# Idle TensorE products moved in a four-stage hybrid model, and VectorE's output ahead of its residual in the attention

## What was changed

In `front` the idle products before the first transposes become 8, 8 and 6 calls instead of 8, 20 and 10. New ones of 512 fp16 columns stand before the two products that need `a` (12) and behind them (4). In the scan, new ones of 256 columns stand ahead of the projections of tile 1 (8 and 3). In the attention, new ones stand behind `project_out` in the periods of steps 30 to 33 (4, 14, 4 and 8). VectorE's `output` and `residual` change places in its list.

```diff
@@ front
+            def hold_clock(times):
+                for _ in range(times):
+                    nc.tensor.matmul(DT[:, :], xT[:, 0, 0:P], xT[:, 0, 0:512], start=True, stop=True)
...
             keep_busy(8)
             pe.wait_ge(x_in[0][TILES // G - 1], 16)
-            keep_busy(20)
+            keep_busy(8)
             pe.wait_ge(rows.var_ready, 1)
-            keep_busy(10)
+            keep_busy(6)
...
+            pe.wait_ge(neg_ready, 1)
+            hold_clock(12)
             pe.wait_ge(a_ready, 1)
             av = a[:, :, :].rearrange("p t h -> p (t h)")
             nc.tensor.matmul(CU[:, P:2 * P], c.upto[:, :], av, start=True, stop=True)
             nc.tensor.matmul(CU[:, 2 * P:3 * P], c.ones[:, :], av, start=True, stop=True).then_inc(sums_done, 1)
+            hold_clock(4)
@@ ssm_scan
+            def hold_clock(times):
+                def work():
+                    for _ in range(times):
+                        nc.tensor.matmul(GB[:, 0:256], c.wph[:, 0:P], c.wph[:, 0:256], start=True, stop=True)
+                return work
...
-                         (once(K - 2, slots_transpose), 0), (project(ZB, 0, (zg_ready,), z_proj), 2), (y_transpose, 0),
-                         (once(K - 1, slots_bias), 0), (once(K - 1, keep_busy(3)), 0),
+                         (once(K - 2, slots_transpose), 0), (once(1, hold_clock(8)), 2), (project(ZB, 0, (zg_ready,), z_proj), 2), (y_transpose, 0),
+                         (once(K - 1, slots_bias), 0), (once(K - 1, keep_busy(3)), 0), (once(1, hold_clock(3)), 2),
@@ linear_attention
+            def hold_clock(r, q):
+                times = {STEPS - 4: 4, STEPS - 3: 14, STEPS - 2: 4, STEPS - 1: 8}
+                if isinstance(r, int) and 2 * r + q in times:
+                    pe.wait_ge(qk_ready, STEPS)
+                    for _ in range(times[2 * r + q]):
+                        nc.tensor.matmul(QB[:, 0:2 * P], c.seh[:, 0:P], c.seh[:, 0:2 * P], start=True, stop=True)
...
-            periods(pe, ((o_transpose, -2), (add_up(0), 1), (project_out, -2), (add_up(1), 1), (x_transpose, 4),
+            periods(pe, ((o_transpose, -2), (add_up(0), 1), (project_out, -2), (hold_clock, -2), (add_up(1), 1), (x_transpose, 4),
...
-                          (reciprocal, -1), (residual, -2), (output, -1), (stats, -2)), STEPS, unroll=4)
+                          (reciprocal, -1), (output, -1), (residual, -2), (stats, -2)), STEPS, unroll=4)
```

## What the kernel has to compute

```python
# x: (2, 2048, 128) float32
x = x + ssm(layernorm(x))                # rmsnorm, input projection, convolution of 4 taps, scan over time, gate, output projection
x = x + soft_moe(layernorm(x))           # 16 experts of 64 slots
x = x + linear_attention(layernorm(x))   # 16 heads of 8, below
x = x + soft_moe(layernorm(x))           # the same weights again

def linear_attention_step(carry, qkv):   # q, k = elu(.) + 1
    kv_sum, k_sum = carry
    q_i, k_i, v_i = qkv
    kv_sum = kv_sum + einsum('bhd,bhe->bhde', k_i, v_i)
    k_sum = k_sum + k_i
    num = einsum('bhd,bhde->bhe', q_i, kv_sum)
    den = sum(q_i * k_sum, axis=-1, keepdims=True)
    return (kv_sum, k_sum), num / (den + EPS)
# the outputs then go through one product, out @ Wo.T
```

## The kernel as it stood

| | |
|---|---|
| median of 3 runs | 891.25 us (890.0 to 891.33) |
| profiled execution, its own time | 891.81 us |
| span of the profile | 890.1 us |
| TensorE (PE) busy | 824.4 us, 93% |
| VectorE (DVE) busy | 643.0 us, 72% |
| ScalarE (ACT) busy | 624.0 us, 70% |
| GpSimd (POOL) busy | 420.6 us, 47% |
| mean granted TensorE clock | 0.981 |

### One profiled run, no edit

How to read it: one execution, slowest core, us unless ns; L and a number is a source line. 1 busy time by engine, 2 the same in 40 slices (tenths; PEclk the granted TensorE clock), 3 DMA queues, 4 the chain that set the end, 5 groups by cost and what they waited for, 6 DMA issues and landing times. The chain is left out here.

```text
span 890.1 us, 18512 instructions
## 1 busy us (share of the span) xinstructions
PE 824.4 (93%) x6101; PEld 558.3 (63%) x6101; DVE 643.0 (72%) x1548; ACT 624.0 (70%) x1374; POOL 420.6 (47%) x343
## 2 busy tenths in 40 slices
PE   6689999998889999899999999998889999989998
PEld 6567777776565445766666566664565444856665
DVE  5667777676776664788885699999676655677874
ACT  2788777774757676888887555452766767888887
POOL 3268888886532221422221789887442222422222
PEclk8899999999999999999999999999899999999999
DMA  6101111110000000000000000000000000000000
GB/s 157 36 12 44 36 35 35 35 35 19 1 1 1 1 1 1 2 1 1 1 1 1 1 1 0 0 0 1 1 1 1 1 1 0 3 7 20 25 23 27
DMA packets 22240, 12.79 MB, mean 14 GB/s; under 512 B 3300, under 2 KB 22168, under 8 KB 22168
## 3 DMA queue, kind: packets, MB, share of 16 engines
q1 hardware_dynamic: 17608, 10.28, 4.1%
q10 hardware_dynamic: 4560, 1.58, 0.8%
HBM read 9.76 MB, written 2.10 MB: 13 GB/s over the span
## 5 line engine op out<-in xcount | busy, mean ns | idle before, releaser
L1087 POOL TENSOR_TENSOR moe_el<-moe_e,moe_eh 128x512 f16<-128x512 f32 x42 | 48.6, 1157 | 172.4 <-ACT moe_e L1026 168.3
L621 POOL TENSOR_TENSOR moe_el<-moe_e,moe_eh 128x512 f16<-128x512 f32 x42 | 48.6, 1158 | 158.4 <-ACT moe_e L605 158.4
L930 DVE TENSOR_REDUCE moe_mx<-moe_M 128x1 f32<-128x512 f32 x128 | 83.2, 685 | 35.8 <-PE moe_M L784 35.7
L602 ACT ACTIVATE moe_eh<-moe_L,sc 128x512 f16<-128x512 f32 x128 | 88.0, 688 | 26.7 <-PE moe_L L482 25.6
L1023 ACT ACTIVATE moe_eh<-moe_L 128x512 f16<-128x512 f32 x128 | 76.2, 596 | 33.3 <-PE moe_L L772 33.3
L549 DVE TENSOR_REDUCE moe_comb_mx<-moe_M 128x1 f32<-128x512 f32 x112 | 75.6, 684 | 13.9 <-PE moe_M L457 13.9
L951 DVE TENSOR_TENSOR moe_el<-moe_L,moe_eh 128x512 f16<-128x512 f32 x86 | 58.5, 684 | 32.3 <-ACT moe_L L1029 32.1
L2104 PE MATMUL att_CUM<-att_kv,upto 128*128 128x360 f32 (+1 forms) x192 | 78.3, 503 | 1.8 <-POOL att_kv L2190 0.7
L537 DVE TENSOR_TENSOR moe_el<-moe_L,moe_eh 128x512 f16<-128x512 f32 x86 | 59.1, 688 | 28.5 <-ACT moe_L L609 28.3
L2190 POOL TENSOR_TENSOR att_kv<-att_qk,att_vx 128x1152 f32<-128x1152 f32 x32 | 69.6, 2174 | 20.1 <-DVE att_qk L2217 17.9
L609 ACT ACTIVATE moe_L<-moe_L,sc 128x512 f32<-128x512 f32 x86 | 56.9, 662 | 2.8
(11 more groups left out here) (373 smaller groups left out, 2575.9 us busy)
## 6 DMA issues: line engine op xcount, KB each, us to landing
ssm_ew<-in_Wg SPq DMA_DIRECT2D x16, 128.0 KB, 2.1
ssm_ew<-in_Wu SPq DMA_DIRECT2D x16, 128.0 KB, 2.2
ssm_ew<-in_Wd SPq DMA_DIRECT2D x16, 128.0 KB, 2.3
out<-x_res SPq DMA_DIRECT2D x16, 128.0 KB, 2.0
x_res<-in_x_dram ACTq DMA_DIRECT2D x4, 256.0 KB, 6.4
x_res<-in_x_dram SPq DMA_DIRECT2D x4, 256.0 KB, 5.7
se_nat<-in_slot_embeds ACTq DMA_DIRECT2D x1, 512.0 KB, 11.4
front_wp_nat<-in_in_proj_w SPq DMA_DIRECT2D x1, 384.0 KB, 9.2
```

The source lines that it names most:

```text
L602: nc.scalar.activation(self.eh[:, r, :], bank[:, :], ACT.Exp, bias=c.sc[:, k:k + 1]).then_inc(self.exp_hi, 1)
L930: last = nc.vector.tensor_reduce(mx[:, j, c4:c4 + 1], MB[i % 2][:, :], AX.X, ALU.max).then_inc(maxed, 1)
```

## Expected

The prediction took VectorE to bound the attention, its operations back to back in steps of some 3.8 us. Terms: -2.5 - 1.7 - 0.2 + 4.5 - 1.4 = -1.3 us, so 890.0 us; range 886.5 to 893.8 us.

## On the chip

Slower: a run takes 0.95% more time than it did.

The changed kernel takes 898.76 us (median of 4 runs, 897.13 to 901.95) against 891.29 us before (median of 4 runs): a ratio of 1.0095, with a 95% interval of 1.0065 to 1.0126. It is slower by 7.5 us. The profiled execution took 897.13 us, its span is 895.4 us. It is the fastest of the four; two others took 900.36 and 901.95 us, at a mean granted clock of 0.988 instead of 0.996, and have no profile.

The account below looks back on a forecast made before the run.

Parts of the forecast that it names:

- the price of the new order: Attention, VectorE: output waits for the reciprocal, statistics for the residual, up to 0.2 us in some 30 steps, partly hidden: +4.5 us.
- The front: Before the first transposes: fewer idle matmuls let them start near 17.7 us instead of 20.55, partly taken back: -2.5 us.
- The scan's start: Before the sums: twelve idle products fill TensorE's gap for a faster clock; first scan copy 1.7 us sooner: -1.7 us.
- the gap after it: Scan's next gap: table loads hold ScalarE until 51.7 us, so faster TensorE brings at most 0.3 us; counted -0.2 us.
- The end of the attention: Attention's end: output no longer waits for the last but one residual, -1.2 us, and 0.2 us behind: -1.4 us.

## Review

### Why the prediction was wrong, step by step

The forecast was 890.0 us, 886.5 to 893.8; measured were 898.76 us. The main cause of the result is the new order of VectorE's work in the attention: put back alone, it takes the changed kernel from 898.76 to 888.66 us; made alone in the kernel before, it takes that from 891.16 to 903.07 us.

**The step that failed: the price of the new order, +4.5 us.** The forecast saw both places: `output` would have to wait for the reciprocal just ahead of it, and the statistics for the residual just ahead of them. It put each at 0.1 us in some 30 steps, 6 us, and then took a quarter off, because gaps without a known releaser already stood there and might hide part. Measured were 0.33 us a step (3.86 to 4.19 us), 10.4 us from the first output to the last in the profiled execution. The two places came out differently:

- The statistics behind the residual were by far the dearer, and here lies most of the missing time. The forecast let a dependent operation start at once when the one ahead ended, as in its 0.1 us. In the loop it started 0.17 us after that end (566.41 + 0.28 to 566.86), and the residual itself now lasted 0.28 us instead of 0.23. With the statistics moved away, and the reciprocal's wait kept, the step fell from 4.19 to 3.92 us: 0.27 us.
- `output` behind the reciprocal started 0.10 us after its end (565.87 + 0.24 to 566.21), just when it had started with the residual in between. So the move made nothing sooner; it only emptied the slot, 0.17 us behind the place of the operation that had followed the reciprocal before (573.65 to 573.82). With the slot filled again by the statistics, the step fell from 3.92 to 3.82 us: 0.10 us, as forecast.
- Little was hidden. From the start of the reciprocal to that of the next three products it was 1.20 us (565.87 to 567.07), and 0.75 us with the order put back (569.50 to 570.25): 0.45 us more. In a full turn of the loop, four steps, 17.36 us took the place of 15.79, 0.39 us a step; over all 31 distances, with the first and last steps outside the loop, it was 0.33 us. VectorE works almost without a gap in the attention of the kernel before, so its waits lengthened the step, and with it the waits of GpSimd and TensorE for VectorE.

That the later residual itself held up TensorE is ruled out: with output ahead of the residual and the statistics between reciprocal and output, the kernel took 888.15 us.

The Trainium skill has in "VectorE: DVE Perf Modes", section "The DRAIN you can't avoid", that eight chained copies took the same time with a semaphore after each as with one after the last only. In this kernel a wait for the operation just ahead was not free: operations without such a wait start 0.08 us before the one ahead ends (573.65 + 0.25 against 573.82 in the kernel before), those with one 0.10 to 0.17 us after, and the measurement decides.

**The front, -2.5 us: right in size, as far as the runs tell.** The transposes were to start near 17.7 us and did at 17.75; the sums came 2.6 us sooner. With the residual ahead of output again, the long front took 2.7 us more than the short one (891.33 against 888.66 us); the runs overlap (888.81 to 892.55 against 885.94 to 891.71), so this size is rough. Nor does every run keep the gain: in one of 891.71 us, with the residual ahead of output, the clock was at 0.50 from 27 to 31 us, and the attention began only 0.3 us early.

**The scan's start, -1.7 us, and the gap after it, -0.2 us: right in the trace, not in the time.** The scan's first copy came 4.7 us sooner (41.41 to 36.72), 2.1 of them from the full clock behind the front. In the changed kernel's profile this is kept, with another 1.2 us in the first expert stage, where the clock had been 0.66 between 225 and 230 us. But with the new idle products alone and neither the short front nor the new order, the time was that of before, 891.33 against 891.47 us. In the one profile of that kernel the clock falls to 0.66 behind the scan's last tiles, where it had been 1.00, and 1.0 us more is lost in the last stage; whether this is so in its other runs stays open. The forecast took a gain at one place for a gain at the end.

**The end of the attention, -1.4 us: the order brought next to none of it.** The forecast held that output, no longer behind the last but one residual, brings the end 1.2 us nearer, and put 0.2 us on the stage behind. With the new order alone, output did start ahead of that residual, but its transpose on TensorE has to wait for the same residual (0.48 us idle). From the last reciprocal to the last stage it took 4.49 us (633.69 to 638.18) instead of 4.63 (621.87 to 626.50): 0.1 us. The idle products brought 0.6 us there: with them and the old order it was 4.00 us (621.53 to 625.53). In the changed kernel's profile it was 5.05 us (626.99 to 632.04), since its last 8 idle products, at a clock of 0.50, ran until 631.07 us: the next stage began 2.0 us behind the last statistics, where 0.95 us had been enough.

By the medians: the short front -2.7 us, the other idle products about nothing, the order +10.1 us. Each is the difference of two kernels in one chain from before to after, so that they add up to about the measured 7.5 us says nothing more; the order alone, in the kernel before, cost 11.9 us.

### What to carry to other kernels

On an engine that bounds its stage, the order of the list is a schedule of latencies: put an operation that depends on nothing recent between a producer and its reader, and ask of every exchange which pairs become neighbours, at both ends of what is moved, and whether the reader of what comes sooner still waits for what was moved behind it. Price such a pair from a place where the same engine really waits for its own last result in a loop, not as the end of the producer. Idle products that lift the clock at one place are to be judged by the median of several runs, since the clock may fall elsewhere in its stead; and in a stage's last step they are best left out where they bring nothing: without them the last stage began 0.94 us behind the last statistics instead of 1.2, at the same median.

### What the runs showed of the hardware that was not expected

- The statistics, which wait for the residual just ahead of them on VectorE, started 0.17 us after that one's end in the loop (566.41 + 0.28 to 566.86), but 0.04 us after it in the steps behind the loop, where the program's addresses and wait values are constants (625.40 + 0.28 to 625.72). What in the loop makes the difference was not tried.
- The same program meets different clocks. The four runs of the changed kernel are 897.13 and 897.16 us at a mean granted clock of 0.996, and 900.36 and 901.95 us at 0.988; nine runs with the order put back lie between 885.94 us (0.998) and 891.71 us (0.985). The Trainium skill says in "TensorE: Matmul & The Clock Gate", section "Part 1: The HAM clock gate (the "warmup" mystery)", that the moment at which the clock rises differs from run to run of one kernel. The traces agree: the changed kernel and the one with the statistics between reciprocal and output have the same front, and in their profiles the clock from 11 to 13 us was 1.00 and 0.50.

```profile
11.00:13.00 2.00, 1.94 (x9) 1.00 1.17 293
```

```profile
11.00:13.00 2.00, 1.77 (x8) 0.50 1.18 292
```

These are windows of TensorE alone (window, length, busy (x), PEclk, DMA, GB/s), the first of the changed kernel, the second of the other.
